# Reordering a kernel's opening and moving its weight loads from SyncE's queue to ScalarE's

## The diff under test

In the opening ScalarE takes the variances' roots ahead of the copies of the spare rows, and TensorE and VectorE are reordered to match. SyncE asks for x of the first entry, then ones and identity, x of the second entry, then W1, and after that the tables; the wait for x is split in two. The first permutation of W2 comes after that of W1. Filling products are put into the opening (`busy`), and the planned ones may now stand before norm and rope of the first layer. The loads w1, w2, w3 and late are begun by ScalarE, in its own order of pieces, and the planner knows their stages and landing times as ScalarE's.

```diff
...
 AFTER_END = dict(pe=0.21, act=0.155, dve=0.135, sp=0.05, pool=0.05)
-LANDED = dict(high=2.4, low=2.4, kchigh=2.4, kclow=2.4, mrow=2.3, fill=2.7, values=2.9, cvalues=2.9)
+LANDED = dict(w1=3.5, w2=2.7, w3=4.8, high=2.4, low=2.4, kchigh=2.4, kclow=2.4, mrow=2.3, fill=2.7, values=2.9, cvalues=2.9)
 LANDING = 2.3
...
     if b == 0:
-        c += [(("permute1", 0), [("pool", 0.85)], []), (("permute2", 0), [("pool", 0.45)], []),
+        c += [(("permute1", 0), [("pool", 0.85)], []), (("permute2", 0), [("pool", 0.45)], [("permute1", 0)]),
               (("kvc", 0), [("pe", 0.8), ("act", 0.5)], [("permute2", 0), ("vals", 0)]),
               (("kchigh", 0), [("dve", 0.5), ("pool", 1.6)], [("kvc", 0)]),
               (("kclow", 0), [("dve", 0.5), ("pool", 1.6)], [("kchigh", 0, "dve")])]
     else:
-        c += [(("w1", b), [("sp", 0.8)], [("vals", k) for k in range(B)]),
-              (("w2", b), [("sp", 0.4)], [("kvc", 0)] + [("oproj", k) for k in range(B)]),
-              (("w3", b), [("sp", 0.4)], [("down", k) for k in range(B)]), (("late", b), [("sp", 1.7)], [("smax", b, 0), ("masks", 0, 1)])]
+        c += [(("w1", b), [("act", 0.2)], [("vals", k) for k in range(B)]),
+              (("w2", b), [("act", 0.1)], [("kvc", 0)] + [("oproj", k) for k in range(B)]),
+              (("w3", b), [("act", 0.1)], [("down", k) for k in range(B)]), (("late", b), [("act", 0.4)], [("smax", b, 0), ("masks", 0, 1)])]
     return c
...
 ONCE = {"late", "masks"}
+LOADS = {"w1", "w2", "w3", "late"}
 
...
             waiting.remove(j)
-            if engine in ("sp", "pool") and not name.startswith("permute"):
+            if engine in ("sp", "pool") and not name.startswith("permute") or name in LOADS:
                 seen += LANDED.get(name, LANDING)
...
         since = max([end] + [releases(*last[k]) for k in covered if last[k]])
-        if at - since > WARM_GAP and (l is None or l or piece[0] not in ("norm", "rope", "vals", "smax", "kvc")):
+        if at - since > WARM_GAP and (l is None or l or piece[0] not in ("vals", "smax", "kvc")):
             found[piece, l] = int((at - since) * WARM_SHARE / WARM_UNIT)
...
 
-        s_first, s_segs, s_eps = sem("x_loaded"), sem("segments_loaded"), sem("eps_set")
+        s_first, s_other, s_segs, s_eps = sem("x_loaded"), sem("x_other_loaded"), sem("segments_loaded"), sem("eps_set")
         s_tables, s_halves = sem("tables_loaded"), sem("halves_loaded")
...
         N_ZEROS = 2 * B + 3
-        N_FIRST, N_TABLES, N_HALVES = 16 * (B + 1), 16 * (1 + len(PERMUTED)), 16 * (len(TRIANGLES) + 2)
+        N_FIRST, N_OTHER, N_TABLES, N_HALVES = 32, 16 * (B - 1), 16 * (1 + len(PERMUTED)), 16 * (len(TRIANGLES) + 2)
         N_SEGS, N_CONST = 16 * 10, 16 * len(TILES)
...
             sp.dma_start(ONESD[:, :], d["onesd"]).then_inc(s_first, 16)
+            sp.dma_start(IDB[:, :], d["idb"]).then_inc(s_ident, 16)
             for b in range(1, B):
-                sp.dma_start(XO[b][:, :], d["x"][b]).then_inc(s_first, 16)
-            sp.dma_start(IDB[:, :], d["idb"]).then_inc(s_ident, 16)
-            sp.dma_start(SEGC[:, :], d["segc"]).then_inc(s_segc, 16)
+                sp.dma_start(XO[b][:, :], d["x"][b]).then_inc(s_other, 16)
+            sp.dma_start(W1[:, :], d["w1"][0]).then_inc(s_w1, 16)
             sp.dma_start(VEC[:, :], d["vec"]).then_inc(s_tables, 16)
-            sp.dma_start(W1[:, :], d["w1"][0]).then_inc(s_w1, 16)
             sp.dma_start(BV[:, :], d["bv"][0]).then_inc(s_w1, 16)
             for name, tile in PERMUTED.items():
                 sp.dma_start(tile[:, :], d[name].rearrange("(x a) t -> a x t", a=2)).then_inc(s_tables, 16)
 
+            sp.dma_start(SEGC[:, :], d["segc"]).then_inc(s_segc, 16)
             for a in range(2):
                 sp.dma_start(IDH[a * HALF:(a + 1) * HALF, :, :], d["idb"].rearrange("(h x) t -> x h t", h=2))\
...
             for name, tile in TRIANGLES.items():
                 sp.dma_start(tile[:, :], d[name]).then_inc(s_halves, 16)
+            sp.dma_start(W2[:, :], d["w2"][0]).then_inc(s_w2, 16)
             sp.wait_ge(s_zeros, N_ZEROS)
             sp.wait_ge(s_copied, 2)
...
                 spare_rows(sp, KST[b], MROW, KROWS[:, :], s_rows)
                 spare_rows(sp, QST[b], MROW, FILL[:, :], q_landed[b])
-            sp.dma_start(W2[:, :], d["w2"][0]).then_inc(s_w2, 16)
             sp.wait_ge(s_copied, 4)
...
                     regroup(sp, b, OD, 1, den_landed[b])
-                elif s == "w1" and l < LAYERS - 1:
-                    for k in range(B):
-                        sp.wait_ge(W.free(("vals", k), l), W.read(("vals", k), l))
-                    sp.dma_start(W1[:, :], d["w1"][l + 1]).then_inc(s_w1, 16)
-                    sp.dma_start(BV[:, :], d["bv"][l + 1]).then_inc(s_w1, 16)
-                elif s == "w2" and l < LAYERS - 1:
-                    for u in [("kvc", 0)] + [("oproj", k) for k in range(B)]:
-                        sp.wait_ge(W.free(u, l), W.read(u, l))
-                    sp.dma_start(W2[:, :], d["w2"][l + 1]).then_inc(s_w2, 16)
-                elif s == "w3" and l < LAYERS - 1:
-                    for k in range(B):
-                        sp.wait_ge(W.free(("down", k), l), W.read(("down", k), l))
-                    sp.dma_start(W3[:, :], d["w3"][l + 1]).then_inc(s_w3, 16)
-                elif s == "late" and l == 0:
-                    sp.wait_ge(s_mask, N_MASK)
-                    for tile, name in late:
-                        sp.dma_start(tile[:, :], d[name]).then_inc(s_late, 16)
 
...
         def _(pe):
-            pe.wait_ge(s_first, N_FIRST)
-
             def room(u, l=None):
...
 
+            def busy(u, n, lhsT, rhs):
+
+                for _ in range(n):
+                    pe.matmul(W.at(u, 0)[:, 0:512], lhsT, rhs, start=True, stop=True)
+
+            def columns(n):
+
+                return IDB[:, :].rearrange("p (n k) -> p n k", n=1).broadcast_to([P, n, P])
+
+            pe.wait_ge(s_zeros, 1)
+            busy(("rows", 0, 0), 6, QST[0][:, 0, 0:P], QST[0][:, 0, :])
+            pe.wait_ge(s_first, N_FIRST)
             for b in range(B):
+                if b:
+                    pe.wait_ge(s_other, N_OTHER)
                 general(("mean", b, 0), 0, ONESD[:, :], XO[b][:, :])
+            pe.wait_ge(s_ident, 16)
+            busy(("rows", 0, 0), 4, IDB[:, :], columns(NT))
+            for b in range(B):
+                pe.wait_ge(ln_sq[b], 1)
+                general(("var", b, 0), 0, ONESD[:, :], SQR[b][:, :])
             pe.wait_ge(s_choice, N_CHOICE)
...
                 mm.then_inc(W.full(u, 0), 1)
-            for b in range(B):
-                pe.wait_ge(ln_sq[b], 1)
-                general(("var", b, 0), 0, ONESD[:, :], SQR[b][:, :])
+            busy(("mean", 0, 0), 5, IDB[:, :], columns(NT))
 
...
                         .then_inc(silu_ready[b], 1)
-
+                elif s == "w1" and l < LAYERS - 1:
+                    for k in range(B):
+                        act.wait_ge(W.free(("vals", k), l), W.read(("vals", k), l))
+                    act.dma_start(W1[:, :], d["w1"][l + 1]).then_inc(s_w1, 16)
+                    act.dma_start(BV[:, :], d["bv"][l + 1]).then_inc(s_w1, 16)
+                elif s == "w2" and l < LAYERS - 1:
+                    for u in [("kvc", 0)] + [("oproj", k) for k in range(B)]:
+                        act.wait_ge(W.free(u, l), W.read(u, l))
+                    act.dma_start(W2[:, :], d["w2"][l + 1]).then_inc(s_w2, 16)
+                elif s == "w3" and l < LAYERS - 1:
+                    for k in range(B):
+                        act.wait_ge(W.free(("down", k), l), W.read(("down", k), l))
+                    act.dma_start(W3[:, :], d["w3"][l + 1]).then_inc(s_w3, 16)
+                elif s == "late" and l == 0:
+                    act.wait_ge(s_mask, N_MASK)
+                    for tile, name in late:
+                        act.dma_start(tile[:, :], d[name]).then_inc(s_late, 16)
+
+            for b in range(B):
+                root(("var", b, 0), b, 0, 1, ln_rs[b])
             for i in range(2):
...
                 act.sem_inc(W.free(u, 0), 1)
-            for b in range(B):
-                root(("var", b, 0), b, 0, 1, ln_rs[b])
 
...
 
-            choose_rows()
             dve.wait_ge(s_first, N_FIRST)
             for b in range(B):
+                if b:
+                    dve.wait_ge(s_other, N_OTHER)
                 centre(b, 0, XO[b])
-            last_key_columns()
+            choose_rows()
             for b in range(B):
                 normed(b, 0, X[b], x_ready[b])
                 dve.wait_ge(x_ready[b], 1)
                 squares(b)
+            last_key_columns()
             dve.wait_ge(s_tables, N_TABLES)
...
```

## The program it belongs to

```python
h = _layernorm(x)                            # mean and variance over 128 features
for l in range(4):
    n = rmsnorm(h, n1[l])
    q, k, v = split(n @ Wqkv[l].T + bqkv[l])
    q, k = rope(q), rope(k)                  # 16 heads of 8 features
    h = h + merge(softmax(q k^T * scale + causal) @ v) @ Wo[l].T + bo[l]
    qc = rmsnorm(h, n2[l]) @ Wq_c[l].T       # cross-attention to ctx_1024, 77 rows
    kc, vc = split(ctx @ Wkv_c[l].T)
    h = h + merge(softmax(qc kc^T * scale + segments) @ vc) @ Wo_c[l].T
    n = rmsnorm(h, n3[l])
    h = h + silu(n @ Wg[l].T) * (n @ Wu[l].T) @ Wd[l].T
x = x + tanh(g_xattn[0]) * rmsnorm(h, nf)
x = x + tanh(g_ffn[0])   * fp8_dense(_layernorm(x))
x = x + tanh(g_xattn[1]) * two_way_attention(_layernorm(x), ctx)
x = x + tanh(g_ffn[1])   * mixture_of_four_experts(_layernorm(x))
```

## Baseline

| | |
|---|---|
| time, median of 3 runs | 856.24 us (852.53 to 857.29) |
| the profiled execution's own time, its span | 845.82 us, 843.7 us |
| busy: TensorE, VectorE, ScalarE, GpSimd | 703.4 (83%), 507.3 (60%), 421.3 (50%), 61.4 us (7%) |
| chain that ended last, by engine | TensorE 51%, VectorE 25%, ScalarE 14%, issue 6%, DMA 3% |
| granted TensorE clock, 0 to 10, 10 to 20, 20 to 30, 30 to 42, 42 to 60 us | 1.00, 0.79, 0.70, 0.76, 0.50 |
| gathering of od by SyncE | 16 of 256 KB, median 2.5 us from issue to landing |
| largest of the late tiles | 2048 KB, 11.6 us from issue to landing |

### Its profile

The page is one execution under the profiler, slowest core; times in us unless marked ns, Lnnn a source line. Parts: engine busy times, 40 slices in busy tenths (PEclk is TensorE's granted clock), DMA queues, the critical chain, the costliest instruction groups (busy, mean ns, idle before and its releaser), DMA issues.

```text
span 843.7 us, 14193 instructions
## 1 busy us (share of the span) xinstructions
PE 703.4 (83%) x5797; PEld 325.8 (39%) x5799; DVE 507.3 (60%) x851; ACT 421.3 (50%) x576; POOL 61.4 (7%) x107
## 2 busy tenths in 40 slices
PE   4568578897878898978778998877799889899997
PEld 1334333333344433334444343334343325354443
DVE  5799823476898425769864165987633754732502
ACT  4117387563445773635557745365775545333200
POOL 3300100001110000110100001110000000000000
PEclk8759889999998999999999999999999999999999
DMA  5501711212131122211311213040122000000000
GB/s 125 160 21 46 240 40 46 78 32 79 54 96 35 40 60 57 63 54 48 96 36 41 77 40 108 12 118 10 42 60 64 21 25 18 0 1 0 13 0 13
DMA packets 32265, 45.77 MB, mean 54 GB/s; under 512 B 6832, under 2 KB 24240, under 8 KB 31946
## 3 DMA queue, kind: packets, MB, share of 16 engines
q1 hardware_dynamic: 27850, 33.43, 14.4%
q0 software_dynamic: 4352, 11.44, 4.6%
HBM read 12.37 MB, written 0.52 MB: 15 GB/s over the span
## 4 chain that ended last, share of the span: by engine, by line
PE 51%; DVE 25%; ACT 14%; issue 6%; DMA 3%; SPq 1%; ACTq 0%; another core or an unknown queue 0%; DVEq 0%
DVE mx L1683 14%; PE wide L1180 10%; ACT prob L1362 8%; PE wide L1290 7%; PE wide L929 4%; PE wide L1021 4%; PE wide L1298 3%; PE wide L1022 3%; PE wide L1120 3%; PE wide L957 2%; PE wide L1029 2%; PE wide L1199 2%; PE wide L972 1%; DMA od<-oa 1%; ACT ra L1326 1%
## 5 line engine op out<-in xcount | busy, mean ns | idle before, releaser
L1683 DVE TENSOR_REDUCE mx<-wide 128x2 f32<-128x768 f32 (+4 forms) x240 | 233.8, 1034 | 50.5 <-PE wide L1089 27.6
L1362 ACT ACTIVATE prob<-wide 128x1024 f32<-128x1024 f32 (+1 forms) x224 | 212.8, 1025 | 42.1 <-PE wide L1133 41.8
L1057 PE MATMUL wide<-kstack,qstack 64*128 64x512 bf16 (+3 forms) x512 | 69.1, 332 | 41.9 <-DVE mx L1683 19.8
L1120 PE MATMUL wide<-qstack,kstack 64*128 64x384 bf16 (+3 forms) x512 | 67.7, 340 | 28.2 <-DVE mx L1683 12.7
L1180 PE MATMUL wide<-prob,va 128*32 128x512 f32 (+3 forms) x1024 | 75.6, 435 | 6.7 <-ACT prob L1362 6.2
L957 PE MATMUL wide<-ident_bf 128*128 128x512 bf16 x301 | 75.2, 385 | 4.4 <-issue 4.4
L1366 ACT ACTIVATE oa<-wide 128x512 f32<-128x512 f32 x64 | 38.0, 598 | 59.7 <-PE wide L1180 59.7
L1334 ACT ACTIVATE mt<-wide 32x512 bf16<-32x512 f32 x32 | 18.6, 580 | 75.8 <-PE wide L1101 75.8
L1290 PE MATMUL wide<-qstack,wv_t 128*128 128x512 f32 x128 | 55.9, 593 | 0.6 <-DVE qstack L1821 0.6
L1690 DVE TENSOR_TENSOR on<-on,od 128x512 f32<-128x512 f32 x16 | 11.1, 691 | 75.0 <-ACT od L1374 70.5
L1180 PEld LDWEIGHTS wide<-prob,va 128*32 128x32 f32 x1024 | 31.7, 109 | 51.1 <-issue 35.8
(11 more groups left out here) (213 smaller groups left out, 995.9 us busy)
## 6 DMA issues: line engine op xcount, KB each, us to landing
qstack<-part SPq DMA_DIRECT2D x96, 128.0 KB, 2.5
kstack<-part POOLq DMA_DIRECT2D x48, 128.0 KB, 3.3
od<-oa SPq DMA_DIRECT2D x16, 256.0 KB, 2.5
on<-oa POOLq DMA_DIRECT2D x16, 256.0 KB, 2.7
w<-in_w SPq DMA_DIRECT2D x4, 832.0 KB, 4.8
wv_t<-in_wv SPq DMA_DIRECT2D x1, 2048.0 KB, 11.6
w<-in_w SPq DMA_DIRECT2D x4, 320.0 KB, 2.9
qstack<-cross_rows SPq DMA_DIRECT2D x10, 128.0 KB, 3.2
```

The source lines that it names most:

```text
L1057: pe.matmul(slot[:, o:o + keys], QST[b][r, i0 + k, t * P:(t + 1) * P], KST[b][r, i0 + k, 0:keys], start=(k == 0), stop=False, skip_group_c ...
L1120: pe.matmul(slot[:, o:o + L - kt * P], KST[b][r, i, kt * P:(kt + 1) * P], QST[b][r, i, kt * P:L], start=(c == 0), stop=False, skip_group_c ...
L1362: nc.scalar.activation(PR[0:rows, E.buffer(piece, l), :], W.at(piece, l)[0:rows, :], ACT.Exp, scale=SCALE).then_inc(W.free(piece, l), 1)
L1683: v.tensor_reduce(MX[b][:, p, t, :, i:i + n], banks.rearrange("p a (h k) -> p a h k", k=k), AX.X, ALU.max).then_inc(W.free(piece, l), 1)
```

## Measured

New time over old: 1.0049, so close to no change.

| | before | after |
|---|---|---|
| time, median, timed beside each other (20 runs each) | 852.92 us | 856.26 us |
| the profiled execution's span | 843.7 us | 853.8 us |
| granted TensorE clock, 0 to 10, 10 to 20, 20 to 30, 30 to 42, 42 to 60 us | 1.00, 0.79, 0.70, 0.76, 0.50 | 1.00, 0.95, 0.71, 0.75, 0.50 |
| gathering of od behind the late load | 12.38 us | 11.25 us |

The medians differ by 3.3 us. The ratio after to before, which is worked out over the single executions and not from the medians, is 1.0049, 95% interval 1.0031 to 1.0068: slower, by about 4 us.

What follows compares the result with a forecast made beforehand. One chain was taken to bound the opening, VectorE what follows. Opening 7 plus late load 4 minus ScalarE issues 1 gave 10 us off 856.24: 846 us, 835 to 856 in 8 of 10.

Steps and rivals of the forecast that it cites:

- The opening, 7 us: Chain up to first rope: spare rows' copies 3.04 us, permuted weights' wait 2.21, clock 1.5, elsewhere 0.5 saved; sum 7 us.
- The rope's products at nearer full clock, 1.5 us: First rope's four products, 2.05 + 1.34 us before: filling products and single x wait save an estimated 1.5 us.
- Whatever brings the rope forward shifts all that follows: After the opening VectorE is the limit, so an earlier first rope operation there shifts everything later by as much.
- The late load, 4 us: Gathering of od, 12.38 us behind the late load on SyncE's queue: another queue frees 9.9 us at most, 4 counted.
- The issues on ScalarE, 1 us: 16 load issues added on ScalarE, about 0.4 us each, 6 us; at 14% of the chain, a 1 us loss.
- the new order, nothing: The planner's changed costs shift the order in all layers; nothing was counted for it.
- The other side named in the forecast: New order of layers, ScalarE blocked on its loads' waits, loses more than the opening gains: about 862 us; slower 0.08.

## Review

### Why the prediction was wrong

A gain of 10 us was forecast and the kernel became about 4 us slower (ratio 1.0049, 1.0031 to 1.0068). The main cause of that is the move of the W3 loads to ScalarE's queue. Before, SyncE began the 32 KB of maxima's rows, which the next scores need, and 0.75 us later the 832 KB of W3 on the same queue, and the rows' packets went first, 0.3 to 0.8 us ahead of W3's. After, ScalarE begins W3 0.1 to 0.25 us behind the rows on its own queue, the rows' packets start 2.3 to 2.7 us after W3's first and end about with W3's last, and TensorE stands for them: 4.42 us more at three places, and 5.7 us with the lower clock that follows at two of them. With the W3 loads alone put back on SyncE the time was that of the kernel before (ratio 1.0006, 0.9984 to 1.0027); with them alone moved, in the kernel before, it rose by about 3 us (ratio 1.0035, 1.0016 to 1.0054).

A queue of its own did not keep W3 out of the rows' way. The Trainium skill has a rule on this in "DMA: Bandwidth & Descriptors", section "Issuing engines are not separate DMA queues": DMAs begun by several engines run on the same 16 DMA engines, and starting them so saves only the issue time. The trace agrees: the rows on SyncE's queue were held for over 2 us by W3 on ScalarE's. It adds what the move takes away, the order that one queue gave for nothing. The same page of the Trainium skill, section "Queues, rings and completion order", has each DMA engine alternate between queues a whole packet of several descriptors at a time. W3 has 128 row records, eight for each of 16 engines if they are spread evenly (an estimate), and that the rows start only after most of W3 fits this; no run here shows the turns of a single engine.

Two things changed together here, the queue and the start of W3, which came about 0.5 us sooner behind the rows. At the one place where the rows' packets were 0.22 us ahead on two queues (the kernel before with W3 alone moved, first place) nothing was lost, so a later start on ScalarE's queue might have done as well; that wasn't tried.

Step by step:

- *The opening, 7 us.* The forecast took the copies of the spare rows and the wait for W1 out of the opening's chain. The two removals were right as far as they went: the first root of the variances starts at 8.98 us in place of 13.82, and W1 is permuted from 8.60 us on, long before the rope. But the forecast took for granted that everything else that VectorE has to do ahead of the rope had landed. The segment columns (4 KB), put behind two tables on SyncE's queue, landed 12.42 us after their issue in place of 2.6, and VectorE stood for them ahead of the rope. With them moved up, the sine table was the next wait, to 19.36 us. The rope started 1.47 us sooner, and 3.84 us with the columns first, not 7.
- *The rope's products at nearer full clock, 1.5 us.* They took 2.08 + 1.72 us against 2.05 + 1.34. The filling products held the granted clock at 0.95 from 10 to 20 us (0.79 before), but TensorE then waited 5.1 us for the normed x, and the clock from 20 to 30 us was 0.71 (0.70 before). The size was right where that wait was short: with the columns first and the first layer's W3 load put later as well, TensorE waited 2.5 us and the products took 1.12 + 0.87 us, 1.4 us less than before.
- *Whatever brings the rope forward shifts all that follows.* This was the step that failed most widely. The first maxima of the scores wait for the restacked parts of q as well (VectorE's parts, which SyncE lays out for the scores by DMA), and these had only about 0.4 us to spare: TensorE had them at 40.15 us and needs 1.1 us from there to the first maxima (41.13 to 42.21 in the changed kernel), and VectorE was free at 41.65. The load of W3 for the first layer, 832 KB, is begun by SyncE at 27.5 to 28.9 us whatever the rope does, so parts that come sooner run into it: they took 5.4 us to land in place of 3.5. With the rope 3.84 us sooner the first maxima stood at 41.53 us all the same; with that W3 load put behind the maxima's rows as well they came at 37.25 us, 4.4 us sooner than in the kernel before, and 3.8 us of that were left at 221 us. So the step holds once the parts come as early as the rope.
- *The late load, 4 us.* The forecast had the gathering of od freed by another queue. It took 11.25 us in place of 12.38, though it no longer stood behind the load on a queue: its packets now ran among the load's, from 100.80 to 107.14 us, in place of behind them, so by these records it was the load's traffic and no longer the place in a queue that held it. The four issues, 2.5 us on ScalarE, came ahead of the copy of the maxima's rows. Nothing is gained there: the changed kernel was 2.17 us behind the kernel before at 114 us, against 1.74 us at 70 us.
- *The issues on ScalarE, 1 us, and the new order, nothing.* The 16 issues took ScalarE 6.9 us in all (6 forecast); what they cost the chain can't be told apart. The order hardly shifted: ScalarE, VectorE and SyncE take the same pieces in the same order, TensorE moves one piece by three places in the third layer, GpSimd swaps two pairs. The other side named in the forecast, a worse order with a blocked ScalarE, is therefore not what happened; the kernel did become slower, but by the collision of W3 with the maxima's rows, which the forecast put at nothing because it did not consider it.

What stays open: the changed opening by itself, with all loads on SyncE, was 2.7 us slower than the kernel before (ratio 1.0032, 1.0010 to 1.0054). Its trace shows the first maxima 0.2 to 0.3 us later and 1.03 us more near 72 us, where TensorE stood at half clock longer. That clock goes with this opening: the three kernels that have it unaltered show 0.59 to 0.62 from 62 to 72 us, all others 0.75 to 0.95. What in the opening lowers it, and where the rest went, isn't settled, and the kernel with W3 alone put back has the same 1.1 us and is still no slower than the kernel before (ratio 1.0006). Nor can one trace settle it: the kernel with W3 alone moved, which up to 221 us is the kernel before, was 2.97 us behind it there.

### What to carry to other kernels

A queue is an order as well as a carrier: before a large load is moved to another engine's queue, look which small transfers stood ahead of it, and keep the load behind them by a wait or on their queue. Before an early stage's gain is carried to the end, list all that its next consumers wait for, transfers included, and when each of these lands; with a slack of 0.4 us no more than 0.4 us can be gained until the next wait is moved too. And what is pushed back in a queue to let something pass must be checked for its own reader.

### What the runs showed of the hardware

A load's landing depends much on what is ahead of it on its queue: 4 KB took 2.6 us from issue to landing ahead of W1 and the tables, 12.42 us behind them (two tables of 256 KB each among them), and 2.7 us when it was moved up again. A separate queue did not shield a transfer from 3.6 MB on another one (256 KB took 11.25 us, against a median of 2.4 us). A wait of about 2 us of TensorE can cost again behind it: at two of three places the granted clock fell to 0.66 and 0.68 in the next 5 us (1.00 before). And which of two transfers begun 0.1 to 0.25 us apart on two queues goes first is not fixed: with W3 alone moved, the rows began 0.22 us ahead at one of three places and 2.3 to 2.4 us behind at the other two.
